# Eight of twelve rounds of expert-weight turning at the start of attention instead of its end

## What was changed

The order of rounds is changed so that the eight whose weights are loaded first (all of gate, half of up, half of down) come first, and these run before window 0, between the projection of batch 0 and its scores. The first two scores wait for the last low parts. The other two halves are reloaded into freed buffers in windows 2 and 4, the gate rows into freed buffers in windows 1 and 3, each behind the window's own stack reads. Window 8 keeps four rounds (steps 0 to 4), and the shared expert, slot and centring work moves to other steps of it. The split of `w1` goes from VectorE to ScalarE (in window 6) and GpSimd.

```diff
-        ROUNDS = [(k, r) for k in range(3) for r in range(EP // 4)]
+        ROUNDS = [(0, 0), (0, 1), (0, 2), (0, 3), (1, 0), (1, 1), (2, 0), (2, 1), (1, 2), (1, 3), (2, 2), (2, 3)]
+        EARLY = 8
...
# GpSimd, behind its window loop
+                pool.wait_ge(later["w1_hi"], 1)
+                nc.gpsimd.tensor_tensor(T["w1_lo"][:, :], w1[:, :], T["w1_hi"][:, :].bitcast(F32), ALU.subtract).then_inc(later["w1_lo"], 1)
...
# SyncE, in window b
-                    if isinstance(b, int) and b == B:
-                        sp.wait_ge(s["pv"], HG * (B - 1))
-                        sp.dma_start(raw[3], A["L0_ffn_expert_up"]...).then_inc(loads["up1"], 16)
-                        sp.wait_ge(later["tr"], 2)
-                        gates_onto(1, L1A, T["wln_b"])
-                        sp.wait_ge(later["tr"], 4)
-                        sp.dma_start(T["raw"]..., A["L0_ffn_expert_down"][E // 2:E]...).then_inc(loads["down1"], 16)
-                        sp.wait_ge(later["tr"], 6)
-                        gates_onto(2, L1F, T["gb"])
                     if nxt:
                         write_stacks(b + 1)
                         read_stacks(b + 1, 1 - par)
+                    if b == 1:
+                        sp.wait_ge(later["tr"], 2)
+                        gates_onto(1, L1A, T["wln_b"])
+                    if b == 2:
+                        sp.wait_ge(later["tr"], 4)
+                        sp.dma_start(raw[4], A["L0_ffn_expert_up"]...).then_inc(loads["up1"], 16)
+                    if b == 3:
+                        sp.wait_ge(later["tr"], 6)
+                        gates_onto(2, L1F, T["gb"])
+                    if b == 4:
+                        sp.wait_ge(later["tr"], 8)
+                        sp.dma_start(T["down"]..., A["L0_ffn_expert_down"][E // 2:E]...).then_inc(loads["down1"], 16)
...
# VectorE
+                def low_weights(n):
+                    hi, lo = weight_rows(n)
+                    dve.wait_ge(later["hi"], n + 1)
+                    nc.vector.tensor_tensor(lo, ring[n % 2][:, :, :].rearrange("p a n -> p (a n)"), hi.bitcast(F32),
+                                            ALU.subtract).then_inc(later["lo"], 1)
                 def late(n):
-                    if 1 <= n <= 12:
...
+                    if 1 <= n <= 4:
+                        low_weights(EARLY + n - 1)
-                    if n == 2:
+                    if n == 0:
                         ...                       # slot_sq, ss
-                    if n == 9:
+                    if n == 5:
                         ...                       # slot_n
-                    if n == 10:
-                        ...                       # w1_hi, w1_lo
                     if n == 11:
                         ...                       # centring, as before
-                    if n == 14:
+                    if n == 6:
                         ...                       # low part of the shared expert
-                    if n == 15:
+                    if n == 9:
                         ...                       # se_t, se_hi, se_lo
...
                 norm_vector_apply(nc, dve, s, "n", tiles(1), N, 1)
+                for n in range(EARLY):
+                    low_weights(n)
                 nc.vector.tensor_copy(kblk[1][M_ROW:P, :, :, :], T["rows"]...).then_inc(s["blocks"], 1)
                 windows(dve, window)
...
# ScalarE
+                def high_weights(n):
+                    act.wait_ge(later["tr"], n + 1)
+                    nc.scalar.activation(weight_rows(n)[0], ring[n % 2][:, :, :].rearrange("p a n -> p (a n)"), ACT.Copy).then_inc(later["hi"], 1)
...
+                        if isinstance(b, int) and b == B - 2 and k == 15:
+                            act.wait_ge(loads["weights"], 11 * 16)
+                            nc.scalar.activation(T["w1_hi"][:, :], w1[:, :], ACT.Copy).then_inc(later["w1_hi"], 1)
                 modulated(0, 0)
                 high(0)
+                for n in range(2):
+                    high_weights(n)
                 modulated(1, 1)
+                for n in range(2, EARLY):
+                    high_weights(n)
...
# TensorE
                 def scores(b, k, par):
+                    if isinstance(b, int) and b == 0 and k < 2:
+                        pe.wait_ge(later["lo"], EARLY - 1 + k)
...
+                def turn_weights(n):
+                    if n % 2 == 0:
+                        pe.wait_ge(*{0: (loads["gate"], 32), 2: (loads["gate"], 32), 4: (loads["up0"], 16), 6: (loads["down"], 16),
+                                     8: (loads["up1"], 16), 10: (loads["down1"], 16)}[n])
+                    if n >= 2:
+                        pe.wait_ge(later["lo"], n - 1)
+                    for q in range(4):
+                        last = nc.tensor.transpose(bank(n % 2)[:, q * P:(q + 1) * P], raw[n // 2][:, 4 * (n % 2) + q, :], T["ident"][:, :])
+                    last.then_inc(later["tr"], 1)
                 def late(n):
-                    if n < 12:
...
+                    if n < 4:
+                        turn_weights(EARLY + n)
-                    if n == 12:
+                    if n == 4:
                         ...                       # shared expert and gate weights
-                    if n == 13:
+                    if n == 7:
                         ...                       # slots
...
                 transposed(0)
                 project(0)
+                for n in range(2):
+                    turn_weights(n)
                 transposed(1)
+                for n in range(2, EARLY):
+                    turn_weights(n)
                 windows(pe, window)
```

More of the change, by code:

```diff
@@ L151, in network, with raw_weights @@
         slots(nc, T, out, sems)
-def raw_weights(T, last=None):
-    return [T["wln_b"][:, :, :], T["raw"][:, :, :], T["gb"][:, :, :], last]
+def raw_weights(T):
+    return [T["wln_b"][:, :, :], T["raw"][:, :, :], T["gb"][:, :, :], T["down"][:, :, :], T["raw"][:, :, :], T["down"][:, :, :]]
 def prepare(nc, T, A, loads, sems):
@@ L361, in attention @@
         later = sems("w", ["tr", "hi", "lo", "sh_ps", "sh", "sh_lo", "sq", "ss", "sn", "snm", "sr", "slot_n", "slot_ps", "se_t",
-                           "split", "mean0", "mean", "centred", "wo_b"], own)
-        ROUNDS = [(k, r) for k in range(3) for r in range(EP // 4)]
-        raw = raw_weights(T, vaug[(B - 2) % 2][:, 0:B * D].rearrange("p (a d) -> p a d", d=D))
+                           "w1_hi", "w1_lo", "se_hi", "se_lo", "mean0", "mean", "centred", "wo_b"], own)
+        ROUNDS = [(0, 0), (0, 1), (0, 2), (0, 3), (1, 0), (1, 1), (2, 0), (2, 1), (1, 2), (1, 3), (2, 2), (2, 3)]
+        EARLY = 8
+        raw = raw_weights(T)
         RAW = [(gw, "L0_ffn_gate_w"), (shg, "L0_ffn_shared_gate_w"), (shu, "L0_ffn_shared_up_w"), (shd, "L0_ffn_shared_down_w"),
@@ L449, in window @@
                     front, back, tail, nxt, nxt2 = parts(b, inner)
-                    if isinstance(b, int) and b == B:
-                        sp.wait_ge(s["pv"], HG * (B - 1))
-                        sp.dma_start(raw[3], A["L0_ffn_expert_up"].rearrange("(p e) i d -> (e i) p d", e=2)[:, EP // 2:EP, :]
-                                     ).then_inc(loads["up1"], 16)
-                        sp.wait_ge(later["tr"], 2)
-                        gates_onto(1, L1A, T["wln_b"])
-                        sp.wait_ge(later["tr"], 4)
-                        sp.dma_start(T["raw"][:, :, :].rearrange("d p (e i) -> d (p e) i", e=2),
-                                     A["L0_ffn_expert_down"][E // 2:E].rearrange("e d i -> d e i")).then_inc(loads["down1"], 16)
-                        sp.wait_ge(later["tr"], 6)
-                        gates_onto(2, L1F, T["gb"])
                     if nxt:
@@ L463, in window @@
                         read_stacks(b + 1, 1 - par)
+                    if b == 1:
[3 more added lines that the diff above has]
+                        sp.wait_ge(later["tr"], 4)
+                        sp.dma_start(raw[4], A["L0_ffn_expert_up"].rearrange("(p e) i d -> (e i) p d", e=2)[:, EP // 2:EP, :]
+                                     ).then_inc(loads["up1"], 16)
+                    if b == 3:
[3 more added lines that the diff above has]
+                        sp.wait_ge(later["tr"], 8)
+                        sp.dma_start(T["down"][:, :, :].rearrange("d p (e i) -> d (p e) i", e=2),
+                                     A["L0_ffn_expert_down"][E // 2:E].rearrange("e d i -> d e i")).then_inc(loads["down1"], 16)
                 write_stacks(0)
@@ L519, in residual @@
                     nc.vector.tensor_tensor(xb, xb, mb[:, 0:S], ALU.add).then_inc(s["x1"], 1)
-                def late(n):
-                    if 1 <= n <= 12:
[L523 to L526, removed]
-                    if n == 2:
+                def low_weights(n):
[3 more added lines that the diff above has]
+                                            ALU.subtract).then_inc(later["lo"], 1)
+                def late(n):
```

(22 more changed lines are left out.)

## The computation

```python
mod = silu(L0_c) @ L0_wmod                       # shift, scale, gate of both sites; same for L1
h = layernorm(x) * (1 + ca) + sa
x = x + ga * softmax_attention(h)                # 16 heads, keys of 8
h = layernorm(x) * (1 + cb) + sb
# experts: combine = top 8 of 32 sigmoid scores, from the 4 best of 8 groups, normalised
for e in range(32):
    acc += combine[:, e:e+1] * ((silu(h @ Wg[e].T) * (h @ Wu[e].T)) @ Wd[e].T)
x = x + gb * (acc + shared_expert(h))
# layer 1: x + ga * linear_attention(...), x + gb * slots(...)
```

## The kernel as it stood

| what | value |
|---|---|
| median of 3 runs | 633.62 us (630.82 to 635.31) |
| profiled execution, its own time | 636.39 us |
| its span in the trace | 634.6 us |
| PE busy | 519.4 us (82%) |
| DVE busy | 400.2 us (63%) |
| ACT busy | 298.4 us (47%) |
| 27.30 to 39.80 us: PE / DVE / ACT busy | 0.75 / 3.49 / 1.58 us |
| 39.80 to 56.30 us (window 0): PE / DVE / ACT busy | 13.79 / 13.39 / 6.07 us |
| 166 to 182 us: PE / DVE / ACT busy | 15.63 / 12.19 / 10.88 us |
| 182 to 200 us: PE / DVE / ACT busy | 12.71 / 10.55 / 12.10 us |
| 200 to 212 us: PE / DVE / ACT busy | 5.34 / 9.60 / 3.02 us |

### Profiler output for the unedited kernel

How to read it: one execution, slowest core, us unless ns; L and a number is a source line. 1 busy time by engine, 2 the same in 40 slices (tenths; PEclk the granted TensorE clock), 3 DMA queues, 4 the chain that set the end, 5 groups by cost and what they waited for, 6 DMA issues and landing times. The chain is left out here.

```text
span 634.6 us, 9376 instructions
## 1 busy us (share of the span) xinstructions
PE 519.4 (82%) x3098; PEld 409.7 (65%) x3098; DVE 400.2 (63%) x1065; ACT 298.4 (47%) x513; POOL 150.5 (24%) x171
## 2 busy tenths in 40 slices
PE   2348889899986579889999999768736899999985
PEld 2235667666654458678777788456625788888874
DVE  7437877788777466786976867346633565555541
ACT  1106666667675335547446554322302344555452
POOL 4411110100000026454554556502111111111000
PEclk9999998999999589999999999668956899999999
DMA  9363333233221000000000000000000000000002
GB/s 205 91 179 85 97 100 99 64 88 95 56 78 56 18 0 2 0 0 2 0 2 2 0 1 2 0 1 0 2 0 1 0 2 1 0 0 2 2 7 60
DMA packets 34077, 22.16 MB, mean 35 GB/s; under 512 B 12699, under 2 KB 32757, under 8 KB 34037
## 3 DMA queue, kind: packets, MB, share of 16 engines
q1 hardware_dynamic: 27266, 21.45, 12.4%
q10 hardware_dynamic: 6770, 0.21, 0.6%
HBM read 14.29 MB, written 7.36 MB: 34 GB/s over the span
## 5 line engine op out<-in xcount | busy, mean ns | idle before, releaser
L587 DVE TENSOR_REDUCE a_mx<-a_ring 128x2 f32<-128x512 f32 x128 | 86.2, 686 | 36.2 <-PE a_ring L739 36.1
L954 POOL TENSOR_TENSOR e_aw_lo<-e_aw,e_aw_hi 128x512 fp32r<-128x512 f32 x68 | 88.4, 1307 | 67.7 <-ACT e_aw_hi L1105 67.6
L642 ACT ACTIVATE a_pt<-a_st 128x512 f32<-128x512 f32 x128 | 74.8, 596 | 39.4 <-PE a_st L762 38.4
L739 PE MATMUL a_ring<-a_kblk,a_qs 96*128 96x512 f32 x128 | 64.5, 510 | 21.4 <-DMA a_qs<-stacks 18.5
L1032 DVE TENSOR_TENSOR e_su<-e_sg,e_u 128x512 f32<-128x512 f32 x68 | 46.5, 684 | 37.8 <-PE e_u L1163 23.0
L1100 ACT ACTIVATE e_sg<-e_g 128x512 f32<-128x512 f32 x68 | 40.4, 594 | 52.4 <-PE e_g L1163 52.2
L762 PE MATMUL a_st<-a_qs,a_kblk 128*128 128x256 f32 x256 | 55.8, 300 | 1.2 <-ACT a_qs L634 1.2
L1105 ACT ACTIVATE e_aw_hi<-e_aw 128x512 fp32r<-128x512 f32 x68 | 42.4, 627 | 26.0 <-DVE e_aw L1041 24.4
L762 PEld LDWEIGHTS a_st<-a_qs,a_kblk 128*128 128x128 f32 x256 | 47.7, 196 | 10.3 <-ACT a_qs L634 3.4
L739 PEld LDWEIGHTS a_ring<-a_kblk,a_qs 96*128 96x128 f32 x128 | 25.9, 204 | 40.2 <-DVE a_mx L587 16.9
L1041 DVE TENSOR_TENSOR e_aw<-e_su,e_w 128x512 f32<-128x512 f32 x64 | 43.9, 688 | 8.2 <-POOL e_aw_lo L954 1.5
(11 more groups left out here) (318 smaller groups left out, 1173.7 us busy)
## 6 DMA issues: line engine op xcount, KB each, us to landing
stacks<-a_qk_hi SPq DMA_DIRECT2D x32, 128.0 KB, 2.4
a_kblk<-stacks SPq DMA_DIRECT2D x32, 96.0 KB
a_qs<-stacks SPq DMA_DIRECT2D x8, 384.0 KB
stacks<-a_qk_lo SPq DMA_DIRECT2D x16, 128.0 KB, 2.4
out_dram<-x SPq DMA_DIRECT2D x1, 896.0 KB, 4.6
p_wmod<-in_L_wmod_dram SPq DMA_DIRECT2D x2, 384.0 KB
wln_b<-n_L_ffn_expert_gate_dram SPq DMA_DIRECT2D x1, 512.0 KB, 11.0
raw<-n_L_ffn_expert_gate_dram SPq DMA_DIRECT2D x1, 512.0 KB, 9.0
```

The lines of the kernel that those rows point to most:

```text
L587: nc.vector.tensor_reduce(mx[:, qt, g, 2 * ip:2 * ip + 2], ring[k % 2][:, :, :], AX.X, ALU.max).then_inc(s["max"], 1)
L642: nc.scalar.activation(pt[:, g % 2, nt, 2 * ip:2 * ip + 2, :], st[k % 2][:, :, :], ACT.Exp, scale=ATTN_SCALE).then_inc(s["pt"], 1)
L739: nc.tensor.matmul(ring[k % 2][:, :, :].rearrange("p a n -> p (a n)"), qs[par][0:M_ROW, g, qt * P:(qt + 1) * P], kblk[par][0:M_ROW, g, 2 * ...
L954: nc.gpsimd.tensor_tensor(aw_lo[:, n % HL, :], aw[:, n % AW, :], aw_hi[:, n % HL, :].bitcast(F32), ALU.subtract).then_inc(s["aw_lo"], 1)
```

## On the chip

Faster: a run takes 1.1% less time than it did.

Over 20 runs of each kernel the change took 629.85 us (median, 625.81 to 635.48) and the kernel before 636.29 us (630.82 to 641.89). The ratio is 0.9891, with a 95% interval of 0.9869 to 0.9913: 1.1% faster, 6.4 us by the medians. The 633.62 us that stood ahead of the change was the median of three runs. A few executions fell into a slower state; the ratios here are formed without them, so they need not equal the quotient of the two medians. The traces of the two kernels have spans of 634.6 and 628.7 us, 5.9 us apart.

What follows compares the result with a forecast made beforehand. The prediction took the end of attention to be held by rounds chained through TensorE, ScalarE and VectorE, sharing the last window with exponentials and VectorE's loose work. Sum: 633.6 - 8.8 + 1.5 + 0.5 = 626.8 us, range 621.5 to 632.

Steps and rivals of the forecast that it cites:

- The main cause: End of attention, window 8: with four rounds left, head transposes near 199.6 us and VectorE free for them; 8.8 us off.
- The constant fill behind the early rounds: Start of attention: the 2.29 us fill of the second key buffer comes behind eight early rounds, delaying first maxima; +1.5 us.
- The reloads: Windows 1 to 4: loads start behind each stack read and should end before the next stack write; +0.5 us allowed.
- the forecast's example: One reload of 4.1 us, cited for loads that should end before the next stack write.
- The rival in the forecast: Four reloads each push their window back by their whole length: some 15 us back, about 641 us; slower by over 1%: 0.06.
- The 18.5 us of waiting for stacks: Over all windows, the wait of window starts for stacks, cited in support of the rival in the forecast.

## Review

### Why the prediction was right, and which of its terms were not

The forecast was 626.8 us from 633.6, faster by 6.8 us; measured was 6.4 us by the medians of 20 runs, and 629.85 us lies in the forecast range of 621.5 to 632. The main cause was named rightly, but all three terms of the sum were mis-sized, one cost was missing from it, and the errors nearly cancelled: that the total came within half a microsecond of the gain is in part luck. That 629.85 us is 3.2 us above 626.8 us is mostly the start of the sum: 633.6 us was the median of three runs of the kernel before, and 636.29 us is that of 20.

**The main cause: eight rounds fewer in window 8.** In that window a round is a chain of TensorE, ScalarE and VectorE over two PSUM banks, and with twelve of them the last batch's output waits for VectorE. From the first late round to the last batch's reciprocal the kernel before takes 25.82 us, the changed one 14.97 us. With only the split of `w1` and the squares and normalising of the slots moved, all twelve rounds kept, it is 25.93 us and the kernel gains nothing that can be measured (ratio 0.9981, 0.9951 to 1.001); with four rounds, the eight others left out altogether, it is 14.75 us and the ratio is 0.9847 (0.9787 to 0.9908). Both kernels with four rounds also have the shared-expert and slot work at earlier steps of window 8, in the room that the rounds leave; no run has that move by itself, and 1.6 us of the gain can be seen to come from it (from the last head transposes to the reciprocal 2.06 us before, 0.47 us after). The forecast for this term was 8.8 us; it is 10.9 us in the traces. It was undersized by 2 us: stepping the engines through in program order had put the head transposes 16.3 us behind the first late round, and they came after 14.5 us (203.89 - 189.39). The four rounds ended as forecast, 7.6 us behind the start of the first (forecast 7.7 us); from there to the transposes it took 6.9 us and not 8.6 us.

**The constant fill behind the early rounds: forecast +1.5 us, measured nothing.** The step was that eight rounds fill the time to about 39.8 us and push the 2.29 us fill of the key buffer in front of the first maxima. That end does not follow from the forecast's own figures: eight rounds of 1.2 to 1.4 us from 27.4 us on end between 37.0 and 38.6 us, and the fill behind them would then have been late by 0.3 us at most. The rounds were over by 37.51 us, about 1.35 us each from 26.74 us on, and the fill ended at 39.83 us, before the first scores were ready; the first maxima start at 40.42 us, before at 40.63 us.

**What the early rounds do cost was not in the sum.** In all four kernels that have them the traces show 17.54 to 18.08 us for window 0 and 19.28 to 20.26 us for window 1; in the four without, 16.31 to 16.70 and 17.77 to 18.57 us. That is 0.8 to 1.8 us in window 0 and 0.7 to 2.5 us in window 1 (in each group one kernel has a reload behind the stack reads of window 1). In window 0 the writes of the next stacks are declared complete later, which is told below; the wait that this leaves ahead of window 1 (1.65 to 2.13 us) goes with the half clock at its start (a granted clock of 0.50 to 0.64 of the full one in the first 4 us; 1.00 without early rounds; 0.50 throughout would be 1.2 GHz, the lower of the clock's two levels). The times alone do not show this cost: with the reloads held back to window 7, the kernel took 626.54 us with early rounds and 624.82 us without, and the intervals of their ratios overlap.

**The reloads: forecast +0.5 us, measured several microseconds.** The step was that a load issued behind the stack reads lets them through and ends before the next writes. The second half held: the four loads landed 4.7 to 6.3 us after their issue (the forecast's example took 4.1 us), some 5 us ahead of the next writes. The first half failed: the reloads run beside the reads that the next window waits for. The four loads alone, added to the kernel before, make it slower by a ratio of 1.0107 (1.0075 to 1.014), some 6 us. In the traces, with them moved behind the last stack read, the stretch from window 1 to the first late round is 126.00 us in place of 132.23 us; with each held back until the reads had landed, 126.86 us. These are single executions, and the place behind the last stack read is not free: in another kernel with the reloads there the stretch took 131.22 us, because windows 6 and 7 were 3.7 us longer and window 1 was 1.0 us longer.

Of the 6.2 us between 132.23 and 126.00 us, 3.7 us lie between the issue of the stack reads and the next window. The other 2.6 us lie ahead of the issue, and that part of the price is the clock: behind a wait of 1.92 to 2.81 us for stacks the granted clock was 0.65 to 0.72 in the first 4 us of windows 2, 3 and 5, and in windows 2 and 5 the next stack reads went out about 1.1 us later than before. All eight traces agree on that price: in windows 1 to 6 the first write of the next stacks came 5.6 to 6.1 us behind the first scores where the window's first 4 us were at a granted clock of 1.00, and 6.6 to 7.5 us where they were below it. The Trainium skill tells of this in "TensorE: Matmul & The Clock Gate", section "HAM oscillation — how this bites in real kernels": a wait for DMA between bursts of matmuls lets the clock fall, so that the next burst starts slow. This trace agrees, with the numbers just given, though its waits are shorter than those told there; the window after a wait of 1.08 us started at 1.00. The length of the wait alone does not settle it: with the reloads held back one window started at 1.00 behind a wait of 1.97 us, and with the early rounds left out one at 0.57 behind a wait of 1.58 us. What else decides it is open.

The rival in the forecast, that each reload pushes its window back by its whole length and 15 us come back, had the mechanism but a size too large: the four loads alone cost some 6 us, and in the traces about 5 of the 10.9 us gained in the tail came back in windows 1 to 7 and 1 us in window 0, the early rounds' share included. The 18.5 us of waiting for stacks that it pointed to hold 9.83 us ahead of window 0; windows 1 to 7 had 8.7 us of it before and have 11.4 us now. A second point against it: one of the four reloaded windows, window 3, was not longer than before (19.01 and 19.67 us), but that window began at the half clock in both.

What stays open: no kernel here was timed closely enough to say by its time alone that the change with better placed reloads is faster than the change. The medians are 626.54 and 627.39 us against 629.85 us, but the intervals of their ratios to before, 0.981 to 0.993 and 0.977 to 0.997, hold that of the change.

### What to carry to other kernels

Work taken off a crowded last stage pays by what that stage waited for: price it by stepping through the chain that ends it, and check with a run that leaves the work out. Here that was worth 10.9 us. A transfer that is put in a quiet place must be placed against the transfers that the next stage waits for, not against the time at which the queue looks idle: hold it back until those have landed. Here four such loads cost some 6 us behind the reads. And a wait that grows by a microsecond can cost a second one, when TensorE comes out of it at the half clock.

### What the runs showed of the hardware that was not expected

**A fetch of instructions seems to hold up a transfer that a stage waits for.** In window 0 of the changed kernel SyncE waits 2.9 us for the last low part of the stacks to land, 1.8 us before. The DMA view of 46 to 51 us shows the end of those writes; each digit of the first line is an eighth of a microsecond, in tenths, the second line GB/s. First the kernel before:

```profile
DMA  9999469896369975779647897468883000000000
GB/s 254 287 316 328 160 180 221 205 287 213 115 172 205 270 254 164 172 188 295 213 139 172 197 262 254 156 172 213 262 262 115 8 0 0 0 0 0 0 0 0
...
q1 hardware_dynamic: 979, 0.84, 59.7%
```

And the kernel after, where the bulk ends at about 49.7 us too, but a few packets straggle until 50.75 us, and two packets of the instruction queues q8 and q14 lie among the writes:

```profile
DMA  9989889859797467995589895797510000000000
GB/s 320 311 271 307 225 221 287 246 189 238 180 303 246 148 172 172 238 295 180 139 180 270 254 287 156 180 229 254 172 33 0 0 16 8 8 8 16 8 0 0
...
q1 hardware_dynamic: 959, 0.82, 57.9%
q8 instruction: 1, 0.02, 1.3%
q14 instruction: 1, 0.01, 0.4%
```

The one packet of q8 takes 1.3% of 16 engines for 5 us, which is 1.04 us of one engine, about as long as the last packets straggle. In all four kernels with early rounds a packet of q14 lies between 46 and 48 us and one of q8 between 48 and 50.5 us; in the four without them the first such packet from 46 us on falls behind the writes, after 50 us. With them, the stack reads of window 0 went out 6.66 to 7.21 us after the first write, without them 5.56 to 5.60 us. That would fit the early rounds putting more instructions ahead of window 0. That the fetches hold the last packets is not shown: it is read from this coincidence in eight traces, and no run moved a fetch alone. The Trainium skill, "Runtime: NRT & Kernel Launch", section "Instruction fetch mechanics", says that an engine's instructions are refilled in blocks of 16 KiB over a DMA queue while it runs on, and that the cost is mostly hidden. The size fits the 0.02 MB of the packet; as for the cost, these traces have it in the path of the stacks, if the reading above is right.
